# A graph attention layer on one core: VectorE's tables move from SBUF to PSUM, and the last block gets its own order

**Trace summary.** How to read it: one execution, slowest core, us unless ns; L and a number is a source line. 1 busy time by engine, 2 the same in 40 slices (tenths; PEclk the granted TensorE clock), 3 DMA queues, 4 the chain that set the end, 5 groups by cost and what they waited for, 6 DMA issues and landing times.

```text
span 1372.4 us, 39268 instructions
## 1 busy us (share of the span) xinstructions
PE 1036.1 (75%) x15166; PEld 790.9 (58%) x15186; DVE 1085.8 (79%) x2515; ACT 504.5 (37%) x915; POOL 808.4 (59%) x728
## 2 busy tenths in 40 slices
PE   5999999646867667676586448988987888886576
PEld 2444444335756556565465437767866767764465
DVE  6888887766877868678686778899998999887772
ACT  4322222145657556565573222222222222222220
POOL 1000000177768777676766777777777777777720
PEclk9999999878889879798897879999999999988888
DMA  7322221299989998798987999999999999999930
GB/s 239 101 96 92 92 92 55 77 366 319 348 285 326 331 336 313 266 342 283 346 315 266 371 327 358 374 381 367 371 370 385 389 374 371 363 382 344 365 139 26
DMA packets 120145, 389.08 MB, mean 284 GB/s; under 512 B 22877, under 2 KB 26973, under 8 KB 120080
## 3 DMA queue, kind: packets, MB, share of 16 engines
q0 software_dynamic: 101616, 332.67, 66.6%
q1 hardware_dynamic: 18464, 55.52, 11.2%
HBM read 403.63 MB, written 24.75 MB: 312 GB/s over the span
## 4 chain that ended last, share of the span: by engine, by line
DVE 42%; PE 24%; DMA 13%; issue 12%; ACT 6%; POOL 1%; DVEq 1%; ACTq 0%; POOLq 0%
DMA rows<-zrows,idxr 13%; PE acc L1484 10%; PE acc L1510 6%; DVE work L836 6%; PE acc L1402 4%; DVE work L790 4%; DVE er_e L794 4%; ACT work L1292 4%; PE tb L1402 3%; DVE stats L549 2%; DVE work L593 2%; DVE hT_lo L585 2%; DVE rs L565 2%; DVE work L772 2%; DVE work L775 2%
## 5 line engine op out<-in xcount | busy, mean ns | idle before, releaser
L509 POOL DMA_INDIRECT rows<-zrows,idxr x704 | 799.7, 1136 | 441.2 <-DMA zrows<-osum 196.4
L1510 PE MATMUL acc<-rows,work 128*32 128x257 bf16 (+1 forms) x11264 | 361.7, 291 | 131.3 <-DVE work L836 127.7
L1510 PEld LDWEIGHTS acc<-rows,work 128*32 128x32 bf16 x11264 | 318.0, 103 | 182.5 <-DVE work L836 99.8
L1484 PE MATMUL acc<-work 128*128 128x256 f32 x576 | 173.6, 470 | 113.6 <-DVE work L775 97.2
L1484 PEld LDWEIGHTS acc<-work 128*128 128x128 f32 x576 | 137.1, 242 | 149.7 <-DVE work L775 101.8
L1234 ACT ACTIVATE prob_e<-logit 128x36 f32<-128x36 f32 x79 | 18.3, 231 | 539.0 <-DVE logit L820 539.0
L836 DVE TENSOR_TENSOR work<-work,prob_b 128x768 bf16<-128x768 bf16 x235 | 212.6, 959 | 4.3 <-DVE prob_b L830 0.2
L1402 PE MATMUL acc<-rows,hT_hi 128*128 128x512 bf16 x620 | 190.1, 386 | 12.4 <-DVE er_t L593 5.1
L790 DVE TENSOR_TENSOR work<-work,er_b 128x1152 f32<-128x1152 bf16 x79 | 107.3, 1358 | 68.8 <-ACT er_b L1262 64.7
L1244 ACT ACTIVATE osum<-acc,rden 32x256 f32<-32x256 f32 x316 | 147.0, 465 | 19.2 <-DVE rden L847 11.4
L1292 ACT ACTIVATE work<-iota_w,w_code 128x256 f32<-128x256 f16 x288 | 118.6, 495 | 45.4 <-PE acc L1484 45.1
(11 more groups left out here) (162 smaller groups left out, 1218.8 us busy)
## 6 DMA issues: line engine op xcount, KB each, us to landing
xt<-in_x SPq DMA_DIRECT2D x29, 512.0 KB, 3.7
rows<-zrows,idxr POOLq DMA_INDIRECT x704
zrows<-osum SPq DMA_DIRECT2D x19, 516.0 KB, 2.9
out<-yo SPq DMA_DIRECT2D x11, 512.0 KB
yo<-in_x SPq DMA_DIRECT2D x9, 512.0 KB
rows<-in_L_gnn_W SPq DMA_DIRECT2D x8, 512.0 KB, 8.7
x_d<-xt SPq DMA_DIRECT2D x8, 512.0 KB, 5.7
xd<-x_d SPq DMA_DIRECT2D x8, 512.0 KB
```

The costliest lines, as they stand in the source:

```text
L509: pool.indirect_dma_start(rows[:, sl, c, :], None, zrows[:, :], bass.IndirectOffsetOnAxis(ap=idxr[:, sl, c:c + 1], axis=0), bounds_check=l ...
L1484: ins = mm(acc[0][:, HIGH * s:HIGH * (s + 1)], lows[:, c, :], codes[:, c, :], start=(c == 0), stop=(c == C - 1))
L1510: ins = mm(at[SUB * h:SUB * (h + 1), 0:n], spread[sl][:, c, 2 * h + t, :], z[:, z0:z0 + n], start=(c == start and t == 0 and lo == 0), sto ...
```

**Starting point.**

| | us |
|---|---|
| median of 3 executions | 1375.8 |
| lowest and highest | 1374.26, 1381.9 |
| the profiled execution's own time | 1374.27 |
| its span in the profile | 1372.4 |
| VectorE (DVE) busy | 1085.8 (79%) |
| TensorE (PE) busy | 1036.1 (75%) |
| GpSimd (POOL) busy | 808.4 (59%) |
| ScalarE (ACT) busy | 504.5 (37%) |

**Computes.**

```python
def _L0_gnn_ref(h, W, a_l, a_r, src, dst):          # HEADS = 4, 1024 -> 4 x 256
    z = jnp.einsum('ni,hif->nhf', h, W)
    el = jnp.einsum('nhf,hf->nh', z, a_l)
    er = jnp.einsum('nhf,hf->nh', z, a_r)
    e = jax.nn.leaky_relu(el[src] + er[dst], 0.2)
    m = jax.ops.segment_max(e, dst, num_segments=N)
    ex = jnp.exp(e - m[dst])
    s = jax.ops.segment_sum(ex, dst, num_segments=N)
    alpha = ex / s[dst]
    return jax.ops.segment_sum(alpha[:, :, None] * z[src], dst, num_segments=N).reshape(N, 1024)

def _L1_gnn_ref(x, nnz_weight, bias, edge_index):
    row, col = edge_index
    W = jnp.zeros((1024, 1024)).at[row, col].add(nnz_weight)
    return x @ W.T + bias

h = jnp.maximum(_layernorm(x), 0.0)
x = x + _L0_gnn_ref(h, L0_gnn_W, a_l, a_r, src, dst)
h = jnp.maximum(_layernorm(x), 0.0)
x = x + _L1_gnn_ref(h, edge_weight, bias, jnp.stack([src, dst]))
```

**Change tried.** Four tables that VectorE reads move to PSUM, into a tile (`turn`) that is free in this stage: the exponentials with their low parts (`prob_p`, now float32 pairs, written by ScalarE and VectorE), the places 0 to 127 (`places_p`) and the edge weights. VectorE reads the attention terms straight from `small` (`er_p`), and ScalarE's copy `er_b` is gone from this path; TensorE writes `small` before the sums of the fourth window in place of after those of the second. The last block gets functions of its own on VectorE, ScalarE and TensorE: all four parts of the block before it are multiplied after its first window, and its turn, norm and split stand earlier.

```diff
-        prob_e = sb("prob_e", [P, C, HEADS])
-        prob_b = sb("prob_b", [P, C, 2 * HEADS], BF16)
+        prob_b = sb("prob_b", [P, C, HEADS], BF16)
...
+        TABLES = 2 * C * HEADS
+        prob_p = turn[:, 0:TABLES].rearrange("p (c h t) -> p c h t", c=C, h=HEADS)
+        prob_x = turn[:, 0:TABLES].rearrange("p (c x) -> p c x", c=C)
+        places_p = turn[:, TABLES:TABLES + LOW]
+        EDGE0 = TABLES + LOW
+        er_p = small[:, :].rearrange("p (h s d) -> p h s d", h=HEADS, s=SPB)
...
 # build_lows (VectorE)
                 step.link(nc.vector.tensor_tensor(
-                    lows, iota_w[:, None, 0:LOW].to_broadcast([P, C, LOW]),
+                    lows, places_p.unsqueeze(1).to_broadcast([P, C, LOW]),
                     w_low[:, bass.ds(q * C, C)].unsqueeze(2).to_broadcast([P, C, LOW]), ALU.is_equal))
                 nc.vector.tensor_tensor(
-                    lows, lows, w_edge[:, bass.ds(q * C, C)].unsqueeze(2).to_broadcast([P, C, LOW]), ALU.mult
+                    lows, lows, turn[:, bass.ds(q * C + EDGE0, C)].unsqueeze(2).to_broadcast([P, C, LOW]), ALU.mult
...
 # prepare (VectorE)
                 step.link(nc.vector.tensor_tensor(
-                    half, iota_d[:, None, :].to_broadcast([P, C, SUB]),
+                    half, places_p[:, 0:SUB].unsqueeze(1).to_broadcast([P, C, SUB]),
                     dloc[:, bass.ds(q * C, C)].unsqueeze(2).to_broadcast([P, C, SUB]), ALU.is_equal))
-                v.wait_ge(er_loaded, use)
+                v.wait_ge(er_spread, use)
                 nc.vector.tensor_tensor(
                     expand, half.unsqueeze(2).to_broadcast([P, C, HEADS, SUB]),
-                    er_b[:, :, s, :].unsqueeze(1).to_broadcast([P, C, HEADS, SUB]), ALU.mult).then_inc(er_used, 1)
+                    er_p[:, :, s, :].unsqueeze(1).to_broadcast([P, C, HEADS, SUB]), ALU.mult).then_inc(er_used, 1)
...
 # weigh (VectorE)
-                pairs_of = prob_b[:, :, :].rearrange("p c (h t) -> p c h t", t=2)
                 v.wait_ge(exp_done, q + 1)
-                step.link(nc.vector.tensor_copy(pairs_of[:, :, :, 0], prob_e[:, :, :]))
-                step.link(nc.vector.tensor_tensor(pairs_of[:, :, :, 1], prob_e[:, :, :], pairs_of[:, :, :, 0],
+                step.link(nc.vector.tensor_copy(prob_b[:, :, :], prob_p[:, :, :, 0]))
+                step.link(nc.vector.tensor_tensor(prob_p[:, :, :, 1], prob_p[:, :, :, 0], prob_b[:, :, :],
                                                   ALU.subtract))
...
                         spread[s % 2][:, cs], hot[s % 2][:, cs].unsqueeze(2).to_broadcast([P, GCH, 2 * HEADS, SUB]),
-                        prob_b[:, cs, :].unsqueeze(3).to_broadcast([P, GCH, 2 * HEADS, SUB]), ALU.mult
+                        prob_x[:, cs, :].unsqueeze(3).to_broadcast([P, GCH, 2 * HEADS, SUB]), ALU.mult
...
 # VectorE: the last block
+            def last_block(b):
+                n, end = b - 1 - LATER, ENDQ % SPB
+                attend_window(b, 0)
+                finish_sum(b - 1)
+                finish_stats(0, n)
+                finish_norm(0, n)
+                attend_window(b, 1)
+                finish_out(0, n - 1, 0)
+                finish_out(0, n - 1, 1)
+                attend_window(b, end, end=True)
+                finish_lo(0, n)
+                finish_residual(0, n)
...
 # ScalarE
-                nc.scalar.activation(prob_e[:, :, :], logit[:, :, :], ACT.Exp).then_inc(exp_done, 1)
+                nc.scalar.activation(prob_p[:, :, :, 0], logit[:, :, :], ACT.Exp).then_inc(exp_done, 1)
...
-            def take_er(b):
-                act.wait_ge(er_spread, b + 1)
-                if not isinstance(b, int) or b > 0:
-                    act.wait_ge(er_used, SPB * b)
-                nc.scalar.copy(er_b[:, :, :, :].rearrange("p h s d -> p (h s d)"), small[:, :]).then_inc(er_loaded, 1)
...
 # ScalarE, build_block and attend_block
-                    if s == 3:
-                        take_er(b + 1)
...
+            def last_block(b):
+                n, end = b - 1 - LATER, ENDQ % SPB
+                attend_window(b, 0)
+                attend_window(b, 1)
+                finish_h(0, n, (n, LATER))
+                probs(b, end)
+                finish_hi(0, n)
+                take_acc(SPB * b + end - 1, end - 1, None)
...
 # ScalarE, before the first block
-                take_er(0)
+                act.wait_ge(windows_taken, 3)
+                nc.scalar.copy(turn[:, EDGE0:EDGE0 + NWSUB * C], w_edge[:, :])
+                nc.scalar.copy(places_p, iota_w[:, 0:LOW]).then_inc(tables_ready, 1)
...
 # TensorE, spread_er
-                    pe.wait_ge(er_loaded, b)
+                elif not isinstance(b, int) or b > 0:
+                    pe.wait_ge(er_used, SPB * b)
...
 # TensorE, build_block (and attend_block in the same way)
                 for s in range(SPB):
+                    if s == SPB - 1:
+                        spread_er(b + 1)
                     attend(SPB * b + s, s, first)
                     if s == 0 and not first:
                         turn_wblock(b - 1)
-                    if s == 1:
-                        spread_er(b + 1)
                     build_window(b, s)
+
+            def last_block(b):
+                n, end = b - 1 - LATER, ENDQ % SPB
+                attend(SPB * b, 0)
+                for part in range(4):
+                    finish_product(0, n - 1, part)
+                attend(SPB * b + 1, 1)
+                finish_turn(0, n)
+                attend(SPB * b + end, end, start=C - ENDC)
+                for part in range(4):
+                    finish_product(0, n, part)
```

More of the change, by code:

```diff
@@ L256, in gnn_kernel @@
         places_ready = sem("places_ready")
+        tables_ready = sem("tables_ready")
         lows_ready = sem("lows_ready")
@@ L942, in start_other, with attend_block @@
                     finish_norm(1, n)
-            def attend_block(b, more=None, other=None, past=None, own=True, last=False):
+            def last_block(b):
[10 more added lines that the diff above has]
+                finish_residual(0, n)
+            def attend_block(b, more=None, other=None, past=None, own=True):
                 n = b - 1 - LATER
-                end = ENDQ % SPB if last else SPB - 1
-                for s in range(end + 1):
-                    attend_window(b, s, end=last and s == end)
+                for s in range(SPB):
+                    attend_window(b, s)
                     if s == 0 and past is not None:
@@ L956, in attend_block @@
                         finish_stats(0, n)
-                    if s == 1 and not last:
+                    if s == 1:
                         diag_er(b + 1)
-                    if s == 1:
                         finish_norm(0, n)
@@ L963, in attend_block @@
                             finish_residual(1, other)
-                    if s == end:
+                    if s == SPB - 1:
                         finish_residual(0, n)
@@ L1087, in _ @@
                 diag_er(0)
+                v.wait_ge(tables_ready, 1)
                 prepare(0, 0, 1)
@@ L1109, in _ @@
                 looped(2 * LATER + 2, TILES - 1, BLOCK_LINKS, attend_block)
-                attend_block(TILES - 1, last=True)
+                last_block(TILES - 1)
                 last = TILES - 1 - LATER
@@ L1305, in build_block, with attend_block @@
                         weights_hi(b - 1, wblock_turned, turned[0])
-                    if s == 3:
-                        take_er(b + 1)
-            def attend_block(b, other=None, others=LATER, last=False):
+            def last_block(b):
[6 more added lines that the diff above has]
+                take_acc(SPB * b + end - 1, end - 1, None)
+            def attend_block(b, other=None, others=LATER):
                 n = b - 1 - LATER
-                end = ENDQ % SPB if last else SPB - 1
-                for s in range(end + 1):
+                for s in range(SPB):
                     attend_window(b, s)
@@ L1521, in spread_max, with spread_er @@
                 mm(turn[:, P:2 * P], ones[:, :], diag, start=True, stop=True).then_inc(max_spread, 1)
-            def spread_er(b):
+            def spread_er(b, general=False):
                 pe.wait_ge(er_diag_ready, b + 1)
-                if not isinstance(b, int) or b > 0:
+                if general:
                     pe.wait_ge(er_loaded, b)
+                elif not isinstance(b, int) or b > 0:
+                    pe.wait_ge(er_used, SPB * b)
                 mm(small[:, :], ones[:, :], er_diag.rearrange("p h d -> p (h d)"), start=True, stop=True
@@ L1550, in build_block, with attend_block @@
                         turn_wblock(b - 1)
-                    if s == 1:
-                        spread_er(b + 1)
[L1553 to L1560, removed]
+                    build_window(b, s)
+            def last_block(b):
[8 more added lines that the diff above has]
+                    finish_product(0, n, part)
```

(16 more changed lines are left out.)

**After the run.** The kernel now needs 5.4% less time.

The kernel after takes 1303.14 us (median; 1300.57 to 1305.14), the kernel before 1377.06 us beside it (1374.26 to 1381.9). The ratio is 0.9459, with a 95% interval of 0.9426 to 0.9492: 73.9 us less, where 34 us were forecast. The profiled execution's span is 1300.4 us.

The account below looks back on a forecast made before the run. VectorE was taken to set the pace in the build blocks, waiting for er_b, with full DMA engines limiting the gain. 30 us there plus 4 us at the end made 34 us, so 1342 us, between 1322 and 1364.

Parts of the forecast that it names:

- The wait: Build blocks, 320 to 700 us: ending VectorE's 64.7 us wait for ScalarE's copy er_b gives 30 us.
- tables in PSUM cost nothing and give nothing: VectorE's multiplications keep their times with an operand in PSUM: 512 elements take 686 ns, against 687 ns from SBUF.
- The ceiling: Build blocks: the gain stops where DMA engines are full; 0.90 busy against 0.99 leaves some 34 us in 380 us.
- The later blocks, put at nothing: From 900 us to the end of the gathers nothing changes, since the DMA engines stand at 0.99 there.
- The end: Last block: split in front of the residual and turn earlier, the last product following directly, saves 4 us.
- The way to end slower that the prediction named: TensorE late in each block, VectorE waiting as before: 20 us lost over 20 blocks, less 4, 1392 us; slower 0.05.
- The rival on the fast side: GpSimd's issues, 109.61 us for 100, shorten and feed the DMA engines better: 1320 us or less; no own chance given.

**Why the prediction had the direction right and the size wrong.**

The forecast was 34 us less; 74 us were measured. The main cause of the measured gain is a pair of limits, one behind the other, and the change takes away both: VectorE's wait for ScalarE's copy of the attention terms, and the time of GpSimd's gather issues, which VectorE's multiplications lengthen when both of their operands lie in SBUF (a mean of 1136 ns before, 1022 ns after). With the copy alone moved ahead in ScalarE's order, the kernel before took 1346.8 us beside 1373.5 us. With the three tables alone in PSUM (exponentials with their low parts, places, edge weights) it took 1366.8 us. With both it took 1303.5 us beside 1377.8 us, the time of the whole change (1303.1 us). Apart the two give 27 and 7 us, together about 74 us. TensorE's clock does not explain the second step: from 400 to 500 us its mean granted clock, between the levels of 1.2 and 2.4 GHz and as a share of the higher, was 0.91 with the copy moved alone and with both edits (0.87 before), while a build block fell from 53.6 to 49.5 us.

- **The wait was the right place to look.** The prediction took 30 us for ending the 64.7 us wait for the copy; moving the copy alone gave 27 us. But it gave the wrong reason for the limit of that gain: not the DMA engines but GpSimd stopped it. Without the wait, GpSimd was busy 79.59 us from 400 to 500 us with 68 issues, and with a pause of 0.30 us at each that is all of its time. The trace of before held the sign of it: from 320 to 700 us GpSimd was busy 283.45 us with 240 issues, which with the pauses makes 355.45 us, so only some 25 us of the 380 us were open to more issues. That the 30 us came close to 27 us is in part luck.
- **The step that failed: tables in PSUM cost nothing and give nothing.** For VectorE that held: the multiplication by the exponentials took 948 ns after and 959 ns before, the attention terms 1354 and 1358 ns. But the prediction stopped at VectorE. GpSimd's mean issue fell from 1136 to 1022 ns, 80 us over 704 gathers, with no edit on GpSimd. With only the exponentials' tile back in SBUF, in the same float32 format, it rose to 1099 ns and the time by 16.3 us, to 1319.4 us. The Trainium skill states it on the page "SBUF — State Buffer", section "Who interferes with whom": "A DVE instruction with two SBUF inputs contends with a GpSimd instruction that reads SBUF". These traces agree, for a gather whose indices lie in SBUF: 0.99 us undisturbed and 1.78 us for the issue that ended with VectorE's multiplications, at 1014.60 us in the trace of before. In each of the four traced kernels with the exponentials in SBUF, 58 to 61 of the issues longer than 1.05 us end within 0.06 us of the end of such a multiplication, and in each of the four with them in PSUM none does. Another 45 to 67 end 0.86 us after the attention terms' multiplication where it reads the SBUF copy, and none where it reads PSUM.
- **The ceiling was read from the wrong number.** The prediction took the DMA engines' busy share, 0.90 from 400 to 500 us against 0.99 later, and found 34 us to win in 380 us. The bytes moved are the better scale: 316 GB/s in that stretch against 378 GB/s later leaves 380 x (1 - 316/378) = 62 us. A busy DMA engine was not a fast one: a row of 4128 bytes took 186 ns on average from 400 to 640 us in the kernel before, and 177 ns in the kernel after. The eight build blocks gained 53.2 us (456.9 to 403.7 us).
- **The later blocks, put at nothing, gave 15 us.** They fell from 583.1 to 568.1 us. The prediction said that nothing changes from 900 us on and had no term for the 200 us before that. From 960 to 1100 us the stretch stood still, as forecast, with the DMA engines at 0.99 and 1.00. The gain lies outside it: the first three of these blocks, up to 899 us before, went from 156.0 to 149.8 us, and the last four full ones from 201.2 to 192.8 us. With the exponentials back in SBUF the later blocks took 584.4 us, so this part hangs on the place of that tile.
- **The end: 4 us forecast, 3.5 us in the two profiles.** The times alone do not show it: the kernel after with the old order of the last block took 1304.3 us, 1.2 us more, within the spread of its executions. In its profile the end took 45.1 us beside 42.6 us, so about 2.5 us belong to the order. The split moved up as forecast, but the load of the next rows (5.04 us) then stood in the chain.
- **The way to end slower that the prediction named did come, in small.** It was that TensorE reaches its new place late and VectorE waits as long as before. VectorE now waits 34.5 us for TensorE's product of the attention terms, where it waited 64.7 us for the copy. The version that keeps the copy, earlier in ScalarE's order, waits 2.5 us; with the tables it took 395.7 us for the build blocks beside 403.7 us, gave that back later (573.0 beside 568.1 us, and 45.1 beside 42.6 us at the end), and ended equal.
- **The rival on the fast side came closest.** The prediction named shorter issues of GpSimd, with 1320 us or less, and left that outside its range of 1322 to 1364 us. The issues did get shorter and the time fell below 1320 us, though the late stretch it was read from stood still: from 960 to 1100 us there were 100 gathers before and 99 after. There too GpSimd's busy time plus its pauses would have warned: 109.61 us and 100 pauses of 0.30 us is 139.6 us of 140 us, so GpSimd was as full as the DMA engines.

Left open: why the tables together with the moved copy gave 43 us, where 17 to 29 us had been expected before the run. The build blocks account for 429.1 - 395.7 = 33.4 us of it and the later ones for 584.2 - 573.0 = 11.2 us, but how much of that comes from steadier gathers and how much from each table was not separated; the places and the edge weights were not moved back alone. Nor is it clear what gave the build blocks their 53.2 us table by table: with the exponentials alone back in SBUF they rose by only 2.2 us, to 405.9 us, and two traces in which these blocks are the same differ by 2.4 us (403.7 and 401.3 us).

**What to carry to other kernels.**

When a wait is taken away, add up for each engine its busy time and its pauses over the stretch: one that comes to the whole stretch is the first candidate for the next limit, however low its busy share looks. Look at what VectorE's operands do to GpSimd when GpSimd issues the transfers, not only at VectorE's own durations. And try two edits apart and together: here one of them was worth 7 us alone and 43 us behind the other.

**What the runs showed of the hardware that was not expected.**

- A gather issue on GpSimd took 0.99 us undisturbed, with 0.30 us between issues. Its mean moved with the place of VectorE's operands: 1136 ns with all tables in SBUF, 1080 ns with three of them in PSUM, 1022 ns in the kernel after, where the attention terms come from PSUM too, and 1099 ns with nothing but the exponentials put back. VectorE's multiplications themselves moved by 11 ns at most.
- The DMA engines' busy share did not follow their rate in proportion: 0.90 went with 316 GB/s, 0.93 with 333, 0.96 with 354, 1.00 with 379. From 0.90 to 1.00 the share rises by 11% and the rate by 20%.
